# Layer 0 attention on one core: key tiles taken in pairs, four slots for exponentials, heads unrolled, turns reordered

### What does this kernel compute?

```python
q = (hidden_states @ Wq).reshape(b, s, NUM_HEADS, HEAD_DIM)      # 32 heads of 16
kv = hidden_states @ Wkv
k, v = (kv[..., :HEAD_DIM], kv[..., HEAD_DIM:])                  # one k and one v for all heads
scores = jnp.einsum('bqhd,bkd->bhqk', q, k) * scale
bias = slopes[:, None, None] * (pos[None, None, :] - pos[None, :, None]).astype(jnp.float32)
causal = pos[None, :] <= pos[:, None]
scores = jnp.where(causal[None, None], scores + bias[None], -jnp.inf)
attn = jax.nn.softmax(scores, axis=-1)
out = jnp.einsum('bhqk,bkd->bqhd', attn, v).reshape(b, s, h)
return out @ Wo
```

### What does the change do?

Key tiles are taken in pairs (`chunks`). On PE the scores of the next pair, or of the first pair of the next step, stand ahead of the two value products of this pair, which now follow each other. `beside_until` puts the turn and the maxima's scores into the places between these blocks; the turn is the first of them. Exponentials use four slots of `pt` throughout. Scores keep two banks up to tile 6, by their running number n. The head groups are unrolled on PE and ACT; DVE keeps its loop over steps 1 to 4. In step 6 `m_turn` stands fourth in place of second, waits for one more `normalise`, and only the turn of step 7 waits for the split; DVE normalises ahead of the split. The diff, its parts on PE and DVE, and the exponentials:

```diff
@@ -324,27 +324,19 @@
 
         LATE = ST - 1
 
-        def lead(t):
-
-            return min(t + 1, 3 if t >= LATE else 2)
-
-        def place(t, kt, odd):
-
-            return kt % 4 if t >= LATE else (odd * (t + 1) + kt) % 2
-
-        def distance(t, hg, kt):
-
-            return 2 if t < LATE or (isinstance(hg, int) and hg == 0 and kt < 2) else 4
-
...
+        def score_bank(n, t):
+
+            return TB[n % 4 if t >= LATE else n % 2]
+
+        def chunks(t):
+
+            return [tuple(range(k, min(k + 2, t + 1))) for k in range(0, t + 1, 2)]
+
+        def following(t, hg):
+
+            if hg + 1 < HG0:
+                return t, hg + 1
+            return (t + 1, 0) if t + 1 < ST else None
 
         MORE = 2
 
@@ -460,67 +452,66 @@
                 pe.wait_ge(m_free, H0 * (t + 1) + MCREDIT)
                 if t:
                     pe.wait_ge(m_split, 3 * t)
-                    pe.wait_ge(head_done, HG0 * t - MORE)
+                    pe.wait_ge(head_done, HG0 * t - MORE + 1)
                 nc.tensor.transpose(ps[0:H0, TURNB, 0:P], negm[:, t % 2, :], identf[:]).then_inc(m_turned, 1)
 
-            def t_scores(t, hg, kt, odd):
+            def t_scores(t, hg, kt):
 
                 n = unit(t, hg, kt)
-                if t == LATE and isinstance(hg, int) and hg == 0 and kt in (2, 3):
+                if t == LATE and hg == 0 and kt in (2, 3):
                     pe.wait_ge(m_free, H0 * ST + MCREDIT)
-                elif not (isinstance(n, int) and n < 2):
-                    pe.wait_ge(exp_done, n + 1 - distance(t, hg, kt))
-                if t and isinstance(hg, int) and hg == 0 and kt == 0:
+                elif n >= 2:
+                    pe.wait_ge(exp_done, n + 1 - (2 if t < LATE or (hg == 0 and kt < 2) else 4))
+                if t and hg == 0 and kt == 0:
                     pe.wait_ge(m_rows, 48 * (t + 1))
-                out = ps[:, TB[place(t, kt, odd)], :].rearrange("p (h q) -> p h q", h=4)
-                q = qstack[0:T_ROWS, bass.ds(hg * 4, 4), t * P:(t + 1) * P]
+                out = ps[:, score_bank(n, t), :].rearrange("p (h q) -> p h q", h=4)
+                q = qstack[0:T_ROWS, 4 * hg:4 * hg + 4, t * P:(t + 1) * P]
                 last = pe.matmul(out, kstack[0:T_ROWS, tri(t) + kt * P:tri(t) + (kt + 1) * P], q, start=True, stop=kt != t)
                 if kt == t:
                     last = pe.matmul(out, masku[:],
                                      identb[:].unsqueeze(1).to_broadcast([P, 4, P]), start=False, stop=True)
                 last.then_inc(t_filled, 1)
 
-            def values(t, hg, kt, odd):
-
-                if kt == 0 and not (t == 0 and isinstance(hg, int) and hg == 0):
+            def values(t, hg, kt):
+
+                n = unit(t, hg, kt)
+                if kt == 0 and n:
                     pe.wait_ge(acc_copied, hg + HG0 * t)
-                pe.wait_ge(exp_done, unit(t, hg, kt + 1))
+                pe.wait_ge(exp_done, n + 1)
                 for j in range(4):
                     last = pe.matmul(ps[32 * j:32 * j + 32, ACCB, 0:P], vaug[:, kt, :],
-                                     pt[:, place(t, kt, odd), j * P:(j + 1) * P], start=kt == 0, stop=kt == t)
+                                     pt[:, n % PT0, j * P:(j + 1) * P], start=kt == 0, stop=kt == t)
                 last.then_inc(av_done, 1)
 
-            def unit_group(t, hg, odd, following):
-
-                head = isinstance(hg, int) and hg == 0
-                ahead = [lambda k=k: t_scores(t, hg, k, odd) for k in range(lead(t), t + 1)]
-                if following:
-                    nt, nhg, nodd = following
-                    ahead += [lambda k=k: t_scores(nt, nhg, k, nodd) for k in range(lead(nt))]
-                main = []
-                for k in range(t + 1):
-                    if k == t and following and t < LATE:
-                        main.append(ahead.pop(0))
-                    main.append(lambda k=k: values(t, hg, k, odd))
-                    if ahead and (k < t - 1 or t >= LATE):
-                        main.append(ahead.pop(0))
-                main += ahead
+            def unit_group(t, hg):
+
                 beside = maxima_beside(t, hg)
                 side = [lambda j=j: m_scores(beside[0], beside[1] * 4 + j, j) for j in range(4)] if beside else []
-                turned_here = turns_maxima(t, hg)
-                if turned_here:
-                    side.insert(min(1, len(side)), lambda: m_turn(t + 1))
-                steps, at = [], 0
-                for i, s in enumerate(main):
-                    while at < len(side) and at * len(main) // len(side) <= i:
-                        steps.append(side[at])
+                if t or hg:
+                    side.insert(0, lambda: turn(t, hg))
+                if turns_maxima(t, hg):
+                    side.insert(min(3, len(side)), lambda: m_turn(t + 1))
+                own = chunks(t)
+                places, at = 2 * len(own), 0
+
+                def beside_until(place):
+                    nonlocal at
+                    while at < len(side) and at * places < place * len(side):
+                        side[at]()
                         at += 1
-                    steps.append(s)
-                if not (t == 0 and head):
-                    after = steps.index(side[min(1, len(side) - 1)]) + 1 if turned_here else 3
-                    steps.insert(min(after, len(steps) - 1), lambda: turn(t, hg))
-                for step in steps:
-                    step()
+
+                for i, members in enumerate(own):
+                    if i + 1 < len(own):
+                        for k in own[i + 1]:
+                            t_scores(t, hg, k)
+                    elif following(t, hg):
+                        nt, nhg = following(t, hg)
+                        for k in chunks(nt)[0]:
+                            t_scores(nt, nhg, k)
+                    beside_until(2 * i + 1)
+                    for k in members:
+                        values(t, hg, k)
+                    beside_until(2 * i + 2)
 
             def turn(t, hg):
                 u = hg + (HG0 * t - 1)
@@ -528,7 +519,7 @@
                 if not (isinstance(u, int) and u == 0):
                     pe.wait_ge(head_done, u + 1)
 
-                pe.wait_ge(m_split, 3 * min(t + (2 if isinstance(hg, int) and hg >= HG0 - MORE else 1), ST))
+                pe.wait_ge(m_split, 3 * min(t + (2 if isinstance(hg, int) and hg > HG0 - MORE else 1), ST))
                 nc.tensor.transpose(ps[:, TURNB, 0:P], acc_sb[:], identf[:]).then_inc(acc_turned, 1)
 
             pe.wait_ge(aux_in, 32)
@@ -547,12 +538,13 @@
             nc.tensor.transpose(ps[0:1, 4, 0:P], maskf[:], identf[:]).then_inc(any_turned, 1)
             pe.wait_ge(flag_ready, 1)
             pe.wait_ge(m_rows, 48)
-            t_scores(0, 0, 0, 0)
+            t_scores(0, 0, 0)
             for t in range(ST):
                 if t == 1:
                     for n in range(QT, NQ):
                         pe.wait_ge(q_placed[n], Q_PLACED)
-                groups(pe, t, unit_group)
+                for hg in range(HG0):
+                    unit_group(t, hg)
             turn(ST, 0)
 
 
@@ -657,33 +649,32 @@
             for n in range(QT, NQ):
                 q_two_parts(n)
 
-            def exponential(t, hg, kt, odd):
+            def exponential(t, hg, kt):
                 n = unit(t, hg, kt)
                 act.wait_ge(t_filled, n + 1)
-                at = place(t, kt, odd)
-                if not (isinstance(n, int) and n < 2):
-                    act.wait_ge(av_done, n + 1 - distance(t, hg, kt))
-                nc.scalar.activation(pt[:, at, :], ps[:, TB[at], :], ACT.Exp).then_inc(exp_done, 1)
-
-            def unit_group(t, hg, odd, following):
-                for k in range(lead(t), t + 1):
-                    exponential(t, hg, k, odd)
-                if following:
-                    nt, nhg, nodd = following
-                    before = max(1, lead(nt) - 1)
-                    for k in range(before):
-                        exponential(nt, nhg, k, nodd)
+                if n >= PT0:
+                    act.wait_ge(av_done, n + 1 - PT0)
+                nc.scalar.activation(pt[:, n % PT0, :], ps[:, score_bank(n, t), :], ACT.Exp).then_inc(exp_done, 1)
+
+            def unit_group(t, hg):
+                own = chunks(t)
+                for members in own[1:]:
+                    for k in members:
+                        exponential(t, hg, k)
+                after = [(*following(t, hg), k) for k in chunks(following(t, hg)[0])[0]] if following(t, hg) else []
+                for u in after[:1]:
+                    exponential(*u)
                 act.wait_ge(av_done, unit(t, hg, t + 1))
-                if not (t == 0 and isinstance(hg, int) and hg == 0):
+                if t or hg:
                     act.wait_ge(acc_turned, hg + HG0 * t)
```

(25 more changed lines are left out.)

8 lines of the change are left out of this document (removed).

### Where does the old version spend its time?

The page is one execution under the profiler, slowest core; times in us unless marked ns, Lnnn a source line. Parts: engine busy times, 40 slices in busy tenths (PEclk is TensorE's granted clock), DMA queues, the critical chain, the costliest instruction groups (busy, mean ns, idle before and its releaser), DMA issues. The chain is left out here.

```text
span 1834.9 us, 33003 instructions
## 1 busy us (share of the span) xinstructions
PE 1685.9 (92%) x10983; PEld 1269.3 (69%) x10983; DVE 1112.8 (61%) x1967; ACT 717.7 (39%) x1514; POOL 812.4 (44%) x806
## 2 busy tenths in 40 slices
PE   5459989999888999999999999999999999979999
PEld 4323433334766887887887887887887887867887
DVE  5468767731486676676676676676676676643333
ACT  3325545566015514514515515515515515532121
POOL 4029999600065355354354354364354264224332
PEclk9779999999999999999999999999999999989999
DMA  6920000000020000000001000001001001011101
GB/s 123 117 46 2 2 1 2 2 2 13 1 73 25 17 18 25 18 18 26 16 18 30 12 18 30 13 18 30 12 18 30 13 18 53 1 41 54 51 18 46
DMA packets 38716, 49.09 MB, mean 27 GB/s; under 512 B 12373, under 2 KB 20789, under 8 KB 38565
## 3 DMA queue, kind: packets, MB, share of 16 engines
q1 hardware_dynamic: 38586, 47.21, 11.4%
HBM read 37.56 MB, written 2.10 MB: 22 GB/s over the span
## 5 line engine op out<-in xcount | busy, mean ns | idle before, releaser
L1463 DVE TENSOR_TENSOR ptnl<-ps,ptnh 128x512 fp32r<-128x512 f32 (+1 forms) x320 | 203.8, 637 | 136.0 <-ACT ptnh L1381 130.3
L1381 ACT ACTIVATE ptnh<-ps 128x512 fp32r<-128x512 f32 (+1 forms) x320 | 177.6, 555 | 268.6 <-PE ps L1307 265.4
L666 ACT ACTIVATE pt<-ps 128x512 f32<-128x512 f32 x288 | 171.8, 597 | 178.9 <-PE ps L479 90.4
L817 DVE TENSOR_REDUCE negm<-ps 128x128 f32 (+13 forms) x256 | 186.4, 754 | 83.8 <-PE ps L455 70.8
L71 PE MATMUL ps<-xth,wh 128*128 128x512 f32 (+1 forms) x560 | 225.3, 402 | 5.7 <-POOL wl L1924 4.1
L73 PE MATMUL ps<-xth,wl 128*128 128x512 f32 (+1 forms) x560 | 222.8, 398 | 0.0
L72 PE MATMUL ps<-xtl,wh 128*128 128x512 f32 (+1 forms) x560 | 222.7, 398 | 0.0
L1451 DVE TENSOR_REDUCE negm<-ps 128x1 f32<-128x768 f32 (+3 forms) x224 | 183.4, 819 | 34.8 <-PE ps L1285 32.1
L71 PE MATMUL ps<-ptnh,vh 128*128 128x256 f32 x576 | 183.9, 319 | 10.1 <-DVE ptnl L1463 9.6
L980 POOL TENSOR_SCALAR onehot<-idx,lutl 128x512 f32<-128x512 bf16 x64 | 128.0, 2000 | 98.8 <-DVEq L805 92.4
L73 PE MATMUL ps<-ptnh,vl 128*128 128x256 f32 x576 | 161.4, 280 | 0.0
(11 more groups left out here) (220 smaller groups left out, 3816.2 us busy)
## 6 DMA issues: line engine op xcount, KB each, us to landing
raw<-in_w SPq DMA_DIRECT2D x48, 256.0 KB, 2.6
raw<-in_wo SPq DMA_DIRECT2D x32, 256.0 KB, 2.6
qstack<-qpart SPq DMA_DIRECT2D x56, 128.0 KB, 15.5
raw<-in_gate_main SPq DMA_DIRECT2D x10, 256.0 KB, 2.6
raw<-in_up_main SPq DMA_DIRECT2D x10, 256.0 KB, 3.0
raw<-in_down_main SPq DMA_DIRECT2D x10, 256.0 KB, 2.6
resid<-in_x SPq DMA_DIRECT2D x4, 512.0 KB, 5.0
out<-resid SPq DMA_DIRECT2D x8, 256.0 KB, 2.0
```

The costliest lines, as they stand in the source:

```text
L666: nc.scalar.activation(pt[:, at, :], ps[:, TB[at], :], ACT.Exp).then_inc(exp_done, 1)
L817: nc.vector.tensor_reduce(negm[:, t % 2, bass.ds(h, 1)], ps[:, m_bank(t, j):m_bank(t, j) + 4 // m_slots(t), :].rearrange("p b c -> p (b c) ...
L1381: nc.scalar.activation(ptnh[:, i % PT_RING, 0:w], ps[:, b, 0:w], ACT.Copy).then_inc(high_ready, 1)
L1463: nc.vector.tensor_tensor(ptnl[:, i % PT_RING, 0:w], ps[:, b, 0:w], ptnh[:, i % PT_RING, 0:w].bitcast(F32), ALU.subtract).then_inc(low_rea ...
```

### How fast was the old version?

| | before |
|---|---|
| three runs | 1837.31, 1836.81, 1832.80 us |
| profiled execution, its own time | 1836.73 us |
| span of its instructions | 1834.9 us |
| mean granted TensorE clock | 0.968 of full |
| PE busy | 1685.9 us (92%) |
| DVE busy | 1112.8 us (61%) |
| POOL busy | 812.4 us (44%) |
| ACT busy | 717.7 us (39%) |

### What was predicted before the run?

PE bounds ordinary steps, besides a stall in step 6 and POOL's appointment at 240.6 us. Terms +8.1, -8.9, -2.3, -1.1 and -5.3 sum to -9.5 from 1836.73, giving 1827; 8-in-10 range 1818 to 1838.

### Faster or slower?

New time over old: 0.9946, so faster.

The changed kernel took 1826.14 us (median of 15 runs, 1821.3 to 1830.82), the kernel before 1836.21 in the same session (1831.72 to 1840.94). The ratio is 0.9946, with an interval from 0.9935 to 0.9958: faster by 0.54%. I had forecast 1827. The profiled execution took 1830.1 us (span 1828.3), 6.6 less than that of before; the last value products of the two start at 446.50 and 440.63 us, and that is 5.9 of these. That the medians are 10 apart and these two 6.6 lies in the execution that was profiled: it is one of the three slowest of its 15, with a granted clock of 0.971, while the three under 1822 us have 0.975 or 0.976. Why the clock differs between executions of one kernel is not shown.

What follows compares the result with a forecast made beforehand.

Steps and rivals of the forecast that it cites:

- tiles 0 to 3: Slower short steps (3.1, 4.3, 5.0 us in tiles 1 to 3) and DMA waits at seams: +8.1 us, tile 4 starting at 241.
- Pairs: PE's value products side by side: second unit 0.27 us behind the first, no less possible; 0.18 saved per pair.
- Rival 1: Side-by-side products on PE cost 0.36 us, so each pair saves 0.1 only; 1835.7 us, chance 0.19.
- Wait A: PE, unit 3's score waits for unit 1's exponential, behind ACT's copy: 0.75 us a step in tiles 4 to 6.
- wait B: PE, the turn waits for the previous step's division on DVE: 0.1, nearly nothing, 0.4 us in tiles 4, 5, 6.
- Rival 3: The new waits are half as long as summed, 9 us less: 1818 us, chance 0.12.
- ACT becomes the bound: Tile 7: exponentials 0.67 us apart, eight take 5.4 a step; tile takes 42.5 against 47.82, 5.3 us saved.
- Ends of tiles: Last steps of tiles 4 to 6: only step 7's turn waits for the split; the 2 us stall and clock fall go.
- Rival 2: Clock falls in the new stalls of tiles 2 to 6 and the kernel gets slower: 1845 us, chance 0.13.
- Which DVE has done by then: Step 6: `m_turn` now waits for that step's own division, claimed already finished on DVE; no size given.
- My line for being wrong: Prediction wrong if ordinary steps' clock is under 0.95, unit 3's score has no stall, or tile 4 starts after 244 us.
- GpSimd's appointment: Start of tile 4: DVE waits for POOL's `wol`, left at 240.6 us; the wait was to go or fall under 1 us.

Runs made afterwards that it cites:

- experiment 6: Changed kernel, but in tiles 0 to 6 both next exponentials precede the copy, and the turn stands behind the first maximum's score; 1801.5 us, ratio 0.9804.
- experiment 5: Changed kernel, but the turn stands second among the pieces beside, behind the first maximum's score and first pair of products; 1814.7 us, ratio 0.9879.
- experiment 4: Changed kernel, but in tiles 0 to 6 ACT takes both exponentials of the next step ahead of the copy of the sum; 1829.5 us, ratio 0.9959.
- experiment 1: Kernel before, with pairs in tile 7 alone and the old order in tiles 0 to 6; 1826.3 us, ratio 0.9952.
- experiment 8: Changed kernel, but in tile 7 a score stands between any two units' products; 1839.8 us, ratio 1.0024.
- Experiments 9: experiment 6, but tiles 0 to 3 with one score beside one product, turn behind the third step, exponential 1 behind the copy; 1805.2 us, ratio 0.9849.
- experiment 11: Changed kernel, but tiles 0 to 3 in single steps and GpSimd's `wol` subtraction after 6 codes rather than 8; 1808.7 us, ratio 0.9857.
- the best version: experiment 6, but tiles 0 to 3 in single steps and GpSimd's `wol` subtraction after 6 codes rather than 8; 1794.8 us, ratio 0.9782.

### Why was the prediction right, and where it was not?

The forecast's 1827 was right within 0.9 us of the median, by errors of both signs, and so in part by luck. Its sum of -9.5 has these parts, against the two profiled executions:

| term | forecast | measured |
|---|---|---|
| tiles 0 to 3 | +8.1 | +17.7 |
| tile 4 | -8.9 | -7.6 |
| tile 5 | -2.3 | -2.1 |
| tile 6 | -1.1 | -3.0 |
| tile 7 | -5.3 | -10.1 |
| sum | -9.5 | -5.2 (and tile 0 starts 0.7 earlier) |

The parts miss by +9.6 and +1.3 (tiles 0 to 3, tile 4) and by -4.8 and -1.9 (tiles 7 and 6). That leaves 4.3 us between forecast and trace, and the profiled execution happens to lie 4.0 over its median.

**Pairs: the term was mis-sized.** The second products add 0.22 us, not 0.27, and "it can't be less" was wrong. I had taken the pace of a unit's second pass, 0.13 to 0.14, for that of all passes. A window that cuts the first two of four passes off (timeline of PE, kernel after) has the second unit's start, 0.24 behind the first one's at 310.09:

```profile
310.33 0.40 PE L482 MATMUL ps<-pt,vaug 128*32 128x128 f32 x8
```

So the passes behind the second one follow in 0.11. A pair saves 2 x (0.32 + 0.36) - (0.22 + 0.32 + 0.22 + 0.36) = 0.24 us, not 0.18; experiment 6, without the waits, bears that out, with steps of 4.89, 5.46 and 6.38 us where 5.28, 6.15 and 7.15 less 0.24 a pair are 4.80, 5.43 and 6.43. Rival 1 (0.36) is out. The rule of the Trainium skill, "TensorE: Matmul & The Clock Gate" (Part 3, The mechanism), that weight loads overlap running matmuls only where the row group differs, would have made it 0.36 or more; the trace, with all rows in use in every product, shows 0.22.

**Waits A and B: right in place, and as sums nearly so.** Wait A is 0.57 us of idle PE, released by ACT. What both cost is the step less that of experiment 6: 0.90, 0.97 and 1.17 us in tiles 4, 5 and 6, of which B, by experiment 5, adds 0.24, 0.23 and 0.46 behind A. I had 0.85, 0.75 and 1.15 together, with 0.1, nothing and 0.4 for B: tile 5's wait B was missed. Pricing B as what it adds behind A was right, since the turn waits for the longer of the two. It also means that A is worth nothing by itself (experiment 4). Rival 3, waits half as long, is out. The saving of the pairs is, by experiment 6, 0.39, 0.69 and 0.77 us a step where I had 0.36, 0.54 and 0.54. In tile 5 both were under-priced by about 0.2, and the errors cancel; in tile 6 only the saving was. So steps of 5.8, 6.4 and 7.75 came out as 5.79, 6.43 and 7.55.

**Tile 7: the step that failed was "ACT becomes the bound".** The 0.67 us between two exponentials of the earlier trace rows is not ACT's rate but PE's. The second of them starts at 379.40 + 1.27 - 0.60 = 380.07, just behind the end of its score, 379.65 + 0.39 = 380.04 (timeline of PE, kernel before):

```profile
379.65 0.39 PE L477 MATMUL ps<-qstack,kstack 124*128 124x512 bf16 x1
```

In the changed kernel seven of them stand back to back (timeline of ACT, tile 7):

```profile
407.59 0.28 ACT L670 ACTIVATE acc_sb<-ps 128x128 f32<-128x128 f32 x1 [0.22 <-PE ps L482]
407.76 3.63 ACT L657 ACTIVATE pt<-ps 128x512 f32<-128x512 f32 x7
411.64 0.60 ACT L657 ACTIVATE pt<-ps 128x512 f32<-128x512 f32 x1 [0.24 <-PE ps L469]
```

One lasts 0.60 and seven 3.63, so they start (3.63 - 0.60)/6 = 0.505 apart, and eight could be done in about 4.2 with the copy. PE bounds the tile, with a step of 4 x (0.22 + 0.32 + 0.22 + 0.36) = 4.48 for scores and products, 0.22 for the mask and 0.16 for the turn: 4.86, measured 4.87. The old step of 6.13 less the four pairs' 0.96 and less 0.29 of idle PE ((47.82 - 45.82)/7) is 4.88. The tile gains 10.1 us, 4.8 more than forecast, and experiment 1 shows that gain by itself.

**Ends of tiles: right.** The stall behind `m_turn` is gone in tiles 4 to 6. Before, the turn of the sum came 2.33 us after it with 2.06 idle; now it stands at 338.58, and the turn at 341.56 waits for nothing (timeline of PE, tile 5, kernel after):

```profile
338.58 0.27 PE L456 MATMUL ps<-identf,negm 128*32 128x128 f32 x1
338.69 0.60 PE L469 MATMUL ps<-qstack,kstack 124*128 124x512 bf16 x2
...
340.79 0.84 PE L469 MATMUL ps<-qstack,kstack 124*128 124x512 bf16 x2
341.56 0.30 PE L523 MATMUL ps<-identf,acc_sb 128*128 128x128 f32 x1
```

**Rival 2, the clock: out in tiles 4 to 7.** Steps in which PE idles 0.6 to 0.8 us (31.93 - 28.76 over 5 steps, 37.74 - 33.60 over 5) keep a granted clock of 1.00, the level of 2.4 GHz. The Trainium skill, "TensorE: Matmul & The Clock Gate" (A second HAM failure mode: psum-queue depth-cycling), would have had short gaps make it swing; the trace does not agree for gaps of this size. But the clock was low where I had not priced it: in tile 0 (0.71, after 0.79 before), and from the seams of tiles 1 and 3 on, where PE had idled 4.20 us, and 1.30, 0.48 and 0.62 us close together. At the last of these it depends on the execution: in experiment 8, with the same order up to there and the same waits in its trace, tile 4's first step ran at 1.00 and took 5.56 us, not 7.34 at 0.73.

**Tiles 0 to 3: the part that failed, by 9.6 us.** It is 2.6 us in tile 0, 3.6 in tile 1, 0.5 in tile 2 and 2.9 in tile 3 (measured 33.60, 32.25, 35.78 and 43.45). Four readings of it, from the trace:
- Ordinary steps of 3.39, 4.39 and 4.96 us against 3.1, 4.3 and 5.0: right but for tile 1.
- "Which DVE has done by then" is not so in tile 0. There VectorE unpacks codes as well, and `m_turn` waits 1.49 us for the division. The split's last part takes 1.37 us where tile 2's takes 0.28, then the next tile's scores wait for the transfer from 127.81 to 132.46 (from the split's end, 129.24, it takes 3.2 us, as forecast).
- I charged the seams only with their DMA wait. Three of the four are followed by a stretch at the lower clock: 0.71 is the mean of tile 0, and tile 4's first step takes 7.34 us at 0.73 where I had 5.8.
- In tile 3 the split itself was slow. Its four parts (timeline of DVE, then POOL, kernel after) fall beside GpSimd's subtraction, which in the kernel before they did not:

```profile
237.88 0.27 DVE L821 CAST mrows<-ps 32x128 bf16<-32x128 f32 x1
238.18 0.28 DVE L823 TENSOR_TENSOR biasb<-ps,mrows 32x128 f32<-32x128 f32 x1
238.50 1.35 DVE L825 CAST mrows<-biasb 32x128 bf16<-32x128 f32 x1
239.88 1.25 DVE L827 TENSOR_TENSOR mrows<-biasb,mrows 32x128 bf16<-32x128 f32 x1
```

```profile
235.99 5.00 POOL L985 TENSOR_TENSOR wol<-xn,woh 128x512 fp32r<-128x512 f32 x4
```

In tile 2, without such a neighbour, the last two took 0.21 and 0.28. So the split came 2.1 us later, the turn waited 1.30 for it and the clock fell. With the turn later (experiment 5) the split came before the subtraction, at 230.99, and tile 3 took 37.1 us, not 43.5. My line for being wrong, tile 4 later than 244 us, was crossed by 5.8 us. GpSimd's appointment binds nothing any more in the changed kernel: `wol` is done at 240.99, 8.8 us ahead of tile 4.

Experiments 9 and 11 show that the order in the short steps is what costs, since with the old order and all else of the change these tiles take 124 us. That the lower clock and the slow split are what makes seams dearer than their waits is read from the trace, not tried alone. A slow split is not enough by itself: in experiment 11 one of the last two parts takes 0.83 to 1.37 us in each of tiles 0 to 3, beside GpSimd's work on the codes, and these tiles take 124.7 us.

### What carries over to other kernels?

A busy engine's pace in a trace is its own only if none of its instructions waited: 0.67 us between two exponentials was the feeder's pace, and the bound that I made of it was 5 us out. When an order is turned round for long steps, price it in the short ones too, and at the seam between them: here the pairs save about 23 us in tiles 4 to 7 (an estimate, 0.24 x 8 x 12 pairs) and the new order costs 20 in tiles 0 to 3, half of it by the turn's place, and the best version has one order for each. Two waits that end close together are one: take both away (19.8 us in tiles 4 to 6) before judging either (0 and 6.0 alone), and look whether an appointment with a third engine, here `wol`, swallows what was gained ahead of it.
